# A recommendation kernel: the transposed rows, the last quads and the issuing engine of the loads of chunks 1 to 5

**Profiler page.** The page is one execution under the profiler, slowest core; times in us unless marked ns, Lnnn a source line. Parts: engine busy times, 40 slices in busy tenths (PEclk is TensorE's granted clock), DMA queues, the critical chain, the costliest instruction groups (busy, mean ns, idle before and its releaser), DMA issues.

```text
span 408.9 us, 10259 instructions
## 1 busy us (share of the span) xinstructions
PE 374.6 (92%) x4272; PEld 356.8 (87%) x4272; DVE 217.1 (53%) x376; ACT 91.1 (22%) x224; POOL 273.0 (67%) x270
## 2 busy tenths in 40 slices
PE   1658599799989999899999999999999999999987
PEld 1428489789989999899999999999999999999976
DVE  2955596686694864845265516560657064455000
ACT  6240002210222101321042104210331033202312
POOL 5777777787777777777777777777777777600000
PEclk9999769989989999899999999999999999999999
DMA  7866787786646662366666666666554455541000
GB/s 238 216 122 125 173 201 183 168 222 148 163 94 162 161 150 57 49 162 161 143 140 136 135 144 138 146 145 129 123 117 102 74 132 118 115 114 45 2 2 0
DMA packets 102493, 52.67 MB, mean 129 GB/s; under 512 B 71952, under 2 KB 84752, under 8 KB 102384
## 3 DMA queue, kind: packets, MB, share of 16 engines
q1 hardware_dynamic: 86270, 48.99, 48.3%
q0 software_dynamic: 8448, 2.18, 6.0%
q10 hardware_dynamic: 7730, 0.86, 1.5%
HBM read 48.04 MB, written 3.95 MB: 127 GB/s over the span
## 4 chain that ended last, share of the span: by engine, by line
PE 78%; DMA 8%; SPq 5%; POOL 4%; issue 2%; DVE 2%; ACT 0%; DVEq 0%
PE x_ps L716 38%; PE misc_ps L752 17%; PE gram_ps L737 8%; DMA scratch<-emb 5%; PE x_ps L724 4%; POOL emb L394 4%; SPq L281 4%; PE misc_ps L768 4%; PE hot_bank L702 2%; PE misc_ps L761 2%; PE misc_ps L760 2%; DMA emb<-table_dram,rows_sb 1%; DMA turn_in<-scratch 1%; DVE pairs L556 1%; PE misc_ps L775 1%
## 5 line engine op out<-in xcount | busy, mean ns | idle before, releaser
L394 POOL DMA_INDIRECT emb<-table_dram,rows_sb x264 | 271.8, 1030 | 80.3 <-issue 78.2
L716 PE MATMUL x_ps<-w,pairs 128*128 128x128 f32 x1536 | 197.2, 286 | 13.1 <-DVE pairs L556 13.1
L556 DVE TENSOR_TENSOR pairs<-items 128x512 f32<-128x512 f32 x224 | 140.8, 682 | 119.9 <-PE x_ps L724 81.7
L716 PEld LDWEIGHTS x_ps<-w,pairs 128*128 128x128 f32 x1536 | 186.1, 200 | 16.2 <-DVE pairs L556 7.8
L752 PE MATMUL misc_ps<-gram,w_sb 128*128 128x128 f32 x624 | 71.1, 275 | 1.1 <-DVE gram L623 1.1
L752 PEld LDWEIGHTS misc_ps<-gram,w_sb 128*128 128x128 f32 x624 | 70.3, 192 | 1.2 <-issue 1.2
L450 ACT COPY gram<-gram_ps 128x320 f32<-128x320 f32 x126 | 45.6, 453 | 41.0 <-PE misc_ps L761 23.7
L440 ACT COPY x_sb<-x_ps 128x512 f32<-128x512 f32 x32 | 18.7, 585 | 144.3 <-PE x_ps L724 125.9
L600 DVE TENSOR_TENSOR hot<-ids_f,row_numbers 125x1280 bf16<-125x1280 f16 (+1 forms) x56 | 38.7, 752 | 0.6 <-DMA row_numbers<-numbers_dram 0.6
L737 PE MATMUL gram_ps<-spread_e,x_sb 32*128 32x80 f32 x1024 | 36.3, 278 | 0.7 <-ACT x_sb L440 0.7
L737 PEld LDWEIGHTS gram_ps<-spread_e,x_sb 32*128 32x128 f32 x1024 | 31.5, 186 | 4.6 <-ACT x_sb L440 0.9
(11 more groups left out here) (41 smaller groups left out, 104.2 us busy)
## 6 DMA issues: line engine op xcount, KB each, us to landing
items<-scratch SPq DMA_DIRECT2D x159, 144.0 KB
items<-scratch SPq DMA_DIRECT2D x63, 72.0 KB
items<-scratch SPq DMA_DIRECT2D x93, 48.0 KB
emb<-table_dram,rows_sb POOLq DMA_INDIRECT x264, 6.7
turn_in<-scratch SPq DMA_DIRECT2D x64, 64.0 KB
w_sb<-w_dram SPq DMA_DIRECT2D x7, 320.0 KB
scratch<-emb SPq DMA_DIRECT2D x32, 40.0 KB
scratch<-emb SPq DMA_DIRECT2D x15, 80.0 KB
```

The lines of the kernel that those rows point to most:

```text
L394: pool.indirect_dma_start(out=emb[:, e, g, :], out_offset=None, in_=table, in_offset=bass.IndirectOffsetOnAxis(ap=rows_sb[:, c, g:g + 1], ...
L556: last = nc.vector.tensor_tensor(by_block(pairs[:, buf, at + x, :]), by_strip(items[:, slot, FACTOR[n], :]), by_strip(items[:, slot, x, :] ...
L716: mm = nc.tensor.matmul(x1_block(q), pairs[:, c % 2, 1 + g, q * P:(q + 1) * P], w0[:, g, :], start=(g == 0 and q % 2 == 0), stop=ends, ski ...
```

**Timings so far.**

| what | value |
| --- | --- |
| time, median of 3 runs | 411.12 us (407.69 to 411.15) |
| the profiled execution's own time | 410.99 us |
| its span in the profile | 408.9 us |
| TensorE matmuls, busy | 374.6 us, 92% |
| VectorE, busy | 217.1 us, 53% |
| ScalarE, busy | 91.1 us, 22% |
| GpSimd, busy | 273.0 us, 67% |
| DMA queue of SyncE's transfers | 86270 packets, 48.99 MB, 48.3% of 16 engines |

**Reference program.**

```python
e = stack([tbl_f[ids[:, f]] for f in range(39)], axis=1)      # 1024 x 39 x 16
x, outs = e, []
for W in (W0, W1):                                            # 128 x 39*39, 128 x 128*39
    last = x.shape[1]
    inter = (x[:, :, None, :] * e[:, None, :, :]).reshape(B, last * F, D)
    x = einsum('bid,hi->bhd', inter, W)
    outs.append(x.sum(axis=-1))
h = concatenate([concatenate(outs, -1), dense_ctx], axis=1)   # 1024 x 272
y = relu(relu(h @ W_top1 + b_top1) @ W_top2 + b_top2) @ W_top3
```

**Change tried.** The transposed input is loaded in four DMAs, one for each strip of 32 partitions, each with two rows of 128 values a partition, in place of two DMAs of 128 partitions; the second row now comes from `TURN_STEP` (12) rows further on, so that the transposed tile holds fields 0 to 31 and then 12 to 43, and the spread by the mask becomes two VectorE operations (32 fields, then 8). The tail of the quads (partitions 108 and up) is loaded as 18 partitions of two members in the front and 18 of two in the back, and one last partition, in place of three loads of 6 partitions with all four members and one of 2 partitions. A chunk so has six front, four back and four turned loads, where it had eight, three and two. Products and first-layer matmuls use 127 partitions in place of 128. For chunks 1 to 5 the eight back and turned loads are issued by ScalarE, each behind the same waits as the front of that chunk: those of chunk 1 ahead of ScalarE's main loop, those of chunk c+2 after its copy of the first layer of chunk c. In chunk 0 SyncE issues three front loads instead of four itself.

```diff
+A, B, C, T = (0, 1, 4, 14), (0, 2, 9, 17), (0, 5, 16), 6
-SIXTH = CIRCLE // 6
-SHARED = 4
+TAIL_ROWS = CIRCLE // 2
+QUADS = TAIL + TAIL_ROWS + 1
+SHARED = 3
 FRONT = (
 ...
-    (TAIL, SIXTH, 0, 4, CIRCLE_AT, SIXTH),
-    (TAIL + SIXTH, SIXTH, 0, 4, CIRCLE_AT + 2 * SIXTH, SIXTH),
-    (TAIL + 2 * SIXTH, SIXTH, 0, 4, CIRCLE_AT + 4 * SIXTH, SIXTH),
-    (TAIL + 3 * SIXTH, 2, 0, 4, 0, 1),
+    (TAIL, TAIL_ROWS, 0, 2, CIRCLE_AT, T),
+    (TAIL + TAIL_ROWS, 1, 0, 4, 0, 1),
 )
-TURNED_AT = (2 * PACK, 0)
+TURN_STEP = CIRCLE_AT + CIRCLE - ROWS
 BACK = (
 ...
+    (TAIL, TAIL_ROWS, 2, 2, CIRCLE_AT + TAIL_ROWS, T),
 )
+BY_SCALAR = range(1, 6)
 ...
+        def wait_for_rows(eng, c):
+            h = span_of(c)
+            eng.wait_ge(*stored_before[c])
+            if h is not None:
+                eng.wait_ge(small_stored, 16 * CHUNKS * (h + 1))
+            if c >= SLOTS:
+                eng.wait_ge(pairs_done, 3 * (c - SLOTS + 1))
+        def load_turned(eng, c):
+            slot = c % SLOTS
+            if c >= SLOTS:
+                eng.wait_ge(turned_done, c - SLOTS + 1)
+            for r in range(STRIPS):
+                eng.dma_start(turn_in[r * ROWS:(r + 1) * ROWS, slot],
+                              bass.AP(scratch.tensor, c * S_ROWS * COLS + r * P,
+                                      [[COLS, ROWS], [TURN_STEP * COLS, 2], [1, P]])
+                              ).then_inc(turned_loaded[slot], 16)
 ...
-                for n in range(2):
-                    at = (c * S_ROWS + TURNED_AT[n]) * COLS
-                    sp.dma_start(turn_in[:, slot, n, :],
-                                 bass.AP(scratch.tensor, at, [[P, STRIPS], [COLS, ROWS], [1, P]])
-                                 ).then_inc(turned_loaded[slot], 16)
 ...
-                load_rest(c)
+                if c not in BY_SCALAR:
+                    load_rest(c)
 ... (ScalarE)
+            def load_rest(c):
+                wait_for_rows(act, c)
+                load_parts(act, c, BACK, back_loaded)
+                load_turned(act, c)
             store_small(0)
+            load_rest(1)
 ...
                 copy_x1(c)
+                if c + 2 in BY_SCALAR:
+                    load_rest(c + 2)
 ... (VectorE)
-                nc.vector.tensor_tensor(
-                    spread_e[:, c % SPREADS], ...
+                for lo, hi, at in ((0, ROWS, 0), (ROWS, J, 2 * ROWS - TURN_STEP)):
+                    last = nc.vector.tensor_tensor(
+                        spread_e[:, c % SPREADS, :, lo:hi, :], ...
```

More of the change, by code:

```diff
@@ L53 @@
 STORES = 2
-A, B, C = (0, 1, 4, 14), (0, 2, 9, 17), (0, 5, 16)
+A, B, C, T = (0, 1, 4, 14), (0, 2, 9, 17), (0, 5, 16), 6
 TAIL = 3 * CIRCLE
-SIXTH = CIRCLE // 6
-SHARED = 4
+TAIL_ROWS = CIRCLE // 2
+QUADS = TAIL + TAIL_ROWS + 1
+SHARED = 3
 REPEATED = (CIRCLE, CIRCLE, 0, 1, 0, 0)
@@ L65 @@
     (2 * CIRCLE, CIRCLE, 0, 2, CIRCLE_AT + B[0], B[1] - B[0]),
-    (TAIL, SIXTH, 0, 4, CIRCLE_AT, SIXTH),
-    (TAIL + SIXTH, SIXTH, 0, 4, CIRCLE_AT + 2 * SIXTH, SIXTH),
-    (TAIL + 2 * SIXTH, SIXTH, 0, 4, CIRCLE_AT + 4 * SIXTH, SIXTH),
-    (TAIL + 3 * SIXTH, 2, 0, 4, 0, 1),
-)
-TURNED_AT = (2 * PACK, 0)
-J_ROWS = tuple(range(TURNED_AT[0], TURNED_AT[0] + ROWS)) + tuple(range(2 * PACK))
-ONES = J_ROWS.index(FILL)
-J_FIELDS = tuple(j for j in range(J) if j != ONES)
+    (TAIL, TAIL_ROWS, 0, 2, CIRCLE_AT, T),
+    (TAIL + TAIL_ROWS, 1, 0, 4, 0, 1),
+)
+TURN_STEP = CIRCLE_AT + CIRCLE - ROWS
+J_FIELDS = tuple(j for j in range(J) if j != FILL)
 BACK = (
@@ L302, in load @@
             def load(c):
[L303 to L308, removed]
+                wait_for_rows(sp, c)
                 load_parts(sp, c, FRONT[0:SHARED] if c == 0 else FRONT, front_loaded)
@@ L312, in load_rest @@
                 load_parts(sp, c, BACK[0:1] if c == 0 else BACK, back_loaded)
[L313 to L318, removed]
-                for n in range(2):
-                    at = (c * S_ROWS + TURNED_AT[n]) * COLS
-                    sp.dma_start(turn_in[:, slot, n, :],
-                                 bass.AP(scratch.tensor, at, [[P, STRIPS], [COLS, ROWS], [1, P]])
-                                 ).then_inc(turned_loaded[slot], 16)
+                load_turned(sp, c)
             def load_ids(h):
@@ L555, in multiply @@
                 for x in range(count):
-                    last = nc.vector.tensor_tensor(by_block(pairs[:, buf, at + x, :]), by_strip(items[:, slot, FACTOR[n], :]),
-                                                   by_strip(items[:, slot, x, :]), ALU.mult)
+                    last = nc.vector.tensor_tensor(by_block(pairs[0:QUADS, buf, at + x, :]),
+                                                   by_strip(items[0:QUADS, slot, FACTOR[n], :]),
+                                                   by_strip(items[0:QUADS, slot, x, :]), ALU.mult)
                 last.then_inc(pairs_done, 1)
@@ L561, in turn @@
                 slot = c % SLOTS
-                dve.wait_ge(turned_loaded[slot], 32 * (c // SLOTS + 1))
+                dve.wait_ge(turned_loaded[slot], 16 * STRIPS * (c // SLOTS + 1))
                 if c >= 1:
@@ L571, in diagonal @@
                     dve.wait_ge(gram_done, BANKS * (c - SPREADS + 1))
-                nc.vector.tensor_tensor(
[L573 to L576, removed]
+                for lo, hi, at in ((0, ROWS, 0), (ROWS, J, 2 * ROWS - TURN_STEP)):
+                    last = nc.vector.tensor_tensor(
+                        spread_e[:, c % SPREADS, :, lo:hi, :],
+                        turned[:, :, at:at + hi - lo, None].to_broadcast([P, BLOCKS, hi - lo, SB]),
+                        consts_sb[:, None, None, C_MASK:C_EYE].to_broadcast([P, BLOCKS, hi - lo, SB]),
+                        ALU.mult)
+                last.then_inc(diag_done, 1)
             def small_rests(n, step):
@@ L715, in sum_pairs @@
                 for q in range(BLOCKS):
-                    mm = nc.tensor.matmul(x1_block(q), pairs[:, c % 2, 1 + g, q * P:(q + 1) * P], w0[:, g, :],
+                    mm = nc.tensor.matmul(x1_block(q), pairs[0:QUADS, c % 2, 1 + g, q * P:(q + 1) * P], w0[0:QUADS, g, :],
                                           start=(g == 0 and q % 2 == 0), stop=ends, skip_group_check=True)
@@ L722, in sum_squares @@
                 for q in (0, 2, 1, 3):
-                    rows = slice(q // 2 * HALF, q // 2 * HALF + HALF)
+                    rows = slice(q // 2 * HALF, min(q // 2 * HALF + HALF, QUADS))
                     mm = nc.tensor.matmul(x1_block(q), pairs[rows, c % 2, 0, q * P:(q + 1) * P], ws[rows, :],
@@ L759, in mlp1 @@
                     at = misc_ps[:, m * P:(m + 1) * P]
-                    nc.tensor.matmul(at, wt1_sb[:, 0, m * P:(m + 1) * P], gram[:, ONES, :], start=True, stop=False)
+                    nc.tensor.matmul(at, wt1_sb[:, 0, m * P:(m + 1) * P], gram[:, FILL, :], start=True, stop=False)
                     mm = nc.tensor.matmul(at, wt1_sb[:, 1, m * P:(m + 1) * P], z2_sb[:], start=False, stop=True)
@@ L785, in last_mlp @@
                 for m in range(M1):
-                    nc.tensor.matmul(x1_block(m), wt1_sb[:, 0, cut[m]], gram[:, ONES, :], start=False, stop=False,
+                    nc.tensor.matmul(x1_block(m), wt1_sb[:, 0, cut[m]], gram[:, FILL, :], start=False, stop=False,
                                      skip_group_check=True)
@@ L847, in quads @@
         at[row] = CIRCLE + row if row < CIRCLE_AT else (row - CIRCLE_AT) % CIRCLE
-    sets = [[None] * MEMBERS for _ in range(P)]
+    sets = [[None] * MEMBERS for _ in range(QUADS)]
     for part in FRONT + BACK:
@@ L885, in pair_fields @@
     for g, (a, b) in enumerate(PAIRS):
-        for row in range(P):
+        for row in range(QUADS):
             if FIELDS in (sets[row][a], sets[row][b]):
@@ L900, in square_fields @@
     sets = quads()
-    field = np.array([s[0] for s in sets])
+    field = np.zeros(P, int)
     used = np.zeros(P, bool)
+    field[0:QUADS] = [s[0] for s in sets]
     for half in range(0, P, HALF):
         seen = set()
-        for row in range(half, half + HALF):
+        for row in range(half, min(half + HALF, QUADS)):
             used[row] = field[row] not in seen
@@ L920 @@
     gathered = list(range(CIRCLE, FIELDS)) + [FIELDS] * (PACK - LAST) + list(range(CIRCLE))
-    j_order = [order[row - CIRCLE_AT if row >= CIRCLE_AT else CIRCLE + row] for row in (J_ROWS[j] for j in J_FIELDS)]
+    j_order = [order[row - CIRCLE_AT if row >= CIRCLE_AT else CIRCLE + row] for row in J_FIELDS]
     lf, rt, used = pair_fields()
```

**Forecast.** TensorE was taken to bound nearly the whole run, with loads of chunks 1 to 5 pacing it at the start; half of roughly 9 us there gave 411.1 - 4.6 = 406.5 us, 80% range 402 to 411.5 us.

**Effect.** Change in run time: +0.88%.

The changed kernel takes 413.59 us (median; 412.37 to 415.0), the kernel before, run beside it, 409.04 us (407.69 to 411.79): a ratio of 1.0088, 95% interval 1.0059 to 1.0116. It is slower: the medians lie 4.5 us apart, and 0.88% by the ratio is 3.6 us. The two profiled executions lie closer together, 412.37 us after and 410.99 us before, since the first is the fastest of 12 runs of its kernel and the second took longer than its kernel's median; the profiles show the pattern, the medians its size.

What follows compares the result with a forecast made beforehand.

Steps and rivals of the forecast that it cites:

- The steady part: From 200 to 250 us: TensorE busy throughout at full clock, so the change has nothing to give there.
- The wait of 5.01 us for the turned rows of chunk 4: On the chain of waits at chunk 4: this 5.01 us wait was to shrink too.
- the back of chunk 1 can go with the front: Chunk 1: back issued near 36 us instead of 40.18 us, so the chunk ends some 4 us earlier, at better clock.
- half of the 9 us at the start: Start, chunk 1: of roughly 9 us lost to clock and waits, half taken as gain, 4.6 us of the whole time.
- the 4.3 us that the clock cost: Chunk 1: matmuls at low granted clock, about 1.8 us lost in 16 matmuls and 2.5 us in 24.
- the 5 us of waits: Chunk 1: some 5 us more that TensorE loses waiting for pairs, beside the loss to the clock.
- the way to the other side: Chunks 3 to 5: eight issues hold ScalarE 4 us, backs come later, TensorE waits; 414 us; slower by over 1%: 0.10.
- two issues a chunk, about 0.8 us a round: SyncE's loop at the start: two front issues fewer take about 0.8 us from each round.
- 127 partitions cost a matmul what 128 do: Matmuls in the steady part: one partition fewer changes nothing in their cost.

**Why the prediction was wrong.**

Forecast were 406.5 us and a gain; measured were 413.59 us and a loss of 0.9% (interval 0.6 to 1.2%) against 409.04 us.

**The main cause** is that ScalarE issues back and turned loads. With the new load forms and all of them issued by SyncE the kernel took 407.24 us; the change, which differs only in that, takes 413.59 us: 6.3 us, or 1.5% by the ratios to the kernel before (1.0088 and 0.9936). The forms themselves gain about 3 us (ratio 0.9936, interval 0.9903 to 0.9968), which is why the whole change costs only 3.6 to 4.5 us. Of the 6.3 us about 3.1 come with chunks 1 to 3 (ScalarE for these alone: 410.37 us) and 3.6 with chunks 4 and 5 (these alone: 410.82 us); the two add up to 6.7. How the 3.6 us divide between a store kept behind loads on ScalarE's queue and loads in flight beside the front of chunk 5 was not tried apart.

**What held: where the change acts.** The steady part was said to have nothing to give: from 200 to 250 us TensorE is busy for all 50.00 us at full clock before and after. Chunk 1 was to end some 4 us earlier and ended 5.3 us earlier (53.97 against 59.24 us), at a better clock from 50 to 60 us (0.98 in place of 0.54 of full speed), though a lower one from 40 to 50 us (0.68 in place of 0.77). The wait of 5.01 us for the turned rows of chunk 4 did leave the chain, but a store of 5.54 us on the same stretch took its place.

**First failed step: that the back of chunk 1 can go with the front and so end the chunk earlier.** It was booked as a gain, with the DMA engines already 0.8 busy only named as something against it. The front's first products started 5.6 us after its issue when SyncE issued the backs later, behind it, and 8.3 us after it with ScalarE's backs and turned rows issued beside it; the back was used at about 44.3 us either way. The early end of chunk 1 did not come from ScalarE: with all loads on SyncE it ended at 54.34 us. In the other profiles of the new forms the front was used after 5.4 us where nothing was issued beside it and after 9.7 and 10.05 us where something was. When ScalarE, issuing for chunks 1 to 3 only, held its loads until the front had landed, the front took 5.9 us again and the time fell from 410.37 to 406.97 us, with the same loads issued by ScalarE and with its copy blocked for longer. So in these chunks the price is in the loads in flight beside the front, not in the issuing. It reaches the store of chunk 2 too, which waits for gathers: over the six profiles of the new forms it left at 37.98 to 39.01 us with no loads issued beside the front of chunk 1, and at 39.67 to 41.39 us with them.

The Trainium skill, "DMA: Bandwidth & Descriptors", section "Issuing engines are not separate DMA queues", says that DMAs started by different engines all run on the same 16 DMA engines and interleave, and that issuing from several only saves sequencer time. The trace agrees in that the second issuer gained nothing: the back was used no earlier. It was worse than no gain here: the time from the front's issue to its use grew by 2.6 us, and the kernel took 6.3 us more.

**Second failed step: taking half of the 9 us at the start as the gain of the whole.** The 9 us were the low clock and the waits for products in chunk 1. Of the 4.3 us that the clock cost there about 1.7 came back (24 matmuls at low clock still took 5.49 us, the other 24 took 2.92 us); of the 5 us of waits, 4.0 were for products in the trace, and in the changed kernel that wait was 4.2 us. And an earlier chunk 1 is not an earlier end. Of its 5.3 us, 3.5 were gone at chunk 2, whose front was late as well (VectorE started on it at 54.71 us, before at 53.47), and what was left at chunk 4, 1.5 us, turned into a loss of 3.2 us at chunk 5. Over the eight profiled kernels the start of chunk 5's first products (81.69 to 97.40 us) puts the end of its first layer in the same order, and from there to the end of the span all need 299.8 to 303.0 us. Those 3.2 us are as much as most of the kernels differ by, so the order of the profiled times is not this one. What that start waits for differs: in the changed kernel VectorE waited 3.29 us for the front of chunk 5, in the kernel before it did not wait for it but came to it from the one-hots (its work for the looked-up rows), behind the turned rows of chunk 4. The end of chunk 1 (53.97 to 59.60 us) orders nothing; the kernel where it is latest has the shortest profiled time, 406.87 us.

**Third failed step: the way to the other side was seen, but through the wrong wait.** ScalarE's eight issues were said to hold up its copies and the backs of chunks 3 to 5. The backs did not leave later than before: those of chunks 3, 4 and 5 left at 55.85, 66.53 and 78.09 us, before at 59.09, 69.43 and 79.65. The copies hardly mattered: TensorE waited 0.9 us in all for one. What was held was a store on the same queue: the looked-up rows of chunks 5 to 8 left at 71.01 us, 4.6 us behind the copy that they used to follow by 0.01 us, because the loads of chunk 4 were ahead of them. The front of chunk 5 waits for them and left at 78.08 us, before at 74.98. With that one store moved ahead of the loads the kernel took 410.88 us, 2.7 us less; in the one profile of that kernel the front of chunk 5 left sooner after the copy, 6.5 us in place of 11.6, but the loads of chunk 4 were later, so the way of those 2.7 us to the end is not shown. The 414 us of this way lay close to the measured time, by another cause than the one given.

**Fourth: a term left out.** The new forms were taken as neutral but for two issues a chunk, about 0.8 us a round; the issues of a front fell from 3.50 to 2.82 us in chunk 1, 0.7 us, but there was more. The front of chunk 1 was used 7.4 us after its issue in the old forms and 5.6 us in the new ones. With the old forms and ScalarE issuing, the time was 420.49 us, 10 us more than before, so ScalarE's issuing costs less in the new forms. Which of the forms does it, the tail or the turned rows, was not tried apart. That 127 partitions cost a matmul what 128 do held: 24 matmuls at full clock took 2.92 us, before 2.94 us.

The Trainium skill, "DMA: Bandwidth & Descriptors", section "Why a DMA increments its semaphore by 16 and not by 1", has a rule for the number of DMA engines that one load uses: the largest up to 16 that divides the slowest dimension on both sides. An estimate by that page puts the old turned load (128 against 4) on 4 engines and the new one (32 against 32) on 16, the old tail loads on 6 and the new on 9; no run here shows the engines of a load.

**What to carry to other kernels.**

Before loads are given to a second issuing engine, ask what they will be in flight with: here, in the new forms, the load that was needed next was used 5.4 to 5.9 us after its issue with no other load issued beside it, and 8.3 to 10.05 us after it otherwise. One queue had kept the less urgent loads 4 us behind the urgent one without any wait written for it; with two queues such a wait has to be written. List everything else that the helping engine's queue carries and who waits for it: a store put behind eight loads cost 2.7 us, while the copies that they blocked in the same kernel cost TensorE 0.9 us. And test an early gain at the last point where the stage still waits, here chunk 5, not at the first.

**What the runs showed of the hardware that had not been expected.**

The interplay of form and queue is large: giving the loads to ScalarE costs 10 us (420.49 against 410.42 us) in the old forms and 6.3 us (413.59 against 407.24 us) in the new. Loads in flight also delay gathers and stores of other queues: with ScalarE issuing the loads of chunks 1 to 3 beside the fronts, SyncE waited 3.5 us for the gathers ahead of the store of chunk 2, and 1.2 us where ScalarE held its loads until the front had landed. And a wait that TensorE pays directly can be cheaper than late loads: in that second kernel TensorE loses 4.92 us in one piece to a late copy at 44 us, chunk 1 ends 3.9 us later than without that wait (59.60 against 55.75 us), and yet the median is 3.4 us shorter (406.97 against 410.37 us).
